# Placing the last slots' sums and output pieces anew, six probability tiles, and group statistics in the dense bank

**Profiler page.** The page is one execution under the profiler, slowest core; times in us unless marked ns, Lnnn a source line. Parts: engine busy times, 40 slices in busy tenths (PEclk is TensorE's granted clock), DMA queues, the critical chain, the costliest instruction groups (busy, mean ns, idle before and its releaser), DMA issues.

```text
span 2111.2 us, 31126 instructions
## 1 busy us (share of the span) xinstructions
PE 2073.6 (98%) x10552; PEld 1148.2 (54%) x10552; DVE 1698.3 (80%) x2896; ACT 1248.4 (59%) x2321; POOL 1790.4 (85%) x567
## 2 busy tenths in 40 slices
PE   6999999999999999999999999999999999999998
PEld 3455555555555555555555555555555555556542
DVE  5888888888888788888888888888888888887881
ACT  2556666565665656656565565655656566566563
POOL 2688888898898898888898888988988988888995
PEclk9999999999999999999999999999999999999998
DMA  4342233432224332234422334322243322333210
GB/s 127 61 101 55 54 74 81 101 76 58 64 66 101 81 89 48 59 88 101 101 56 57 75 81 101 76 77 51 60 101 81 94 42 61 86 81 81 58 41 23
DMA packets 208668, 156.45 MB, mean 74 GB/s; under 512 B 166528, under 2 KB 166784, under 8 KB 208512
## 3 DMA queue, kind: packets, MB, share of 16 engines
q1 hardware_dynamic: 207936, 152.91, 32.1%
q10 hardware_dynamic: 576, 1.57, 0.3%
HBM read 36.39 MB, written 16.78 MB: 25 GB/s over the span
## 4 chain that ended last, share of the span: by engine, by line
PE 93%; POOL 4%; DVE 1%; ACT 1%; issue 0%; DMA 0%; SPq 0%; ACTq 0%; POOLq 0%; DVEq 0%
PE ps_t L391 24%; PE ps_m L416 21%; PE ps_v L437 21%; PE ps_d L459 10%; PE ps_m L451 6%; PE ps_d L474 5%; PE ps_d L467 5%; POOL acc L876 3%; DVE raw_max L708 1%; ACT pt L626 1%; PE ps_m L467 0%; PE ps_m L459 0%; PE ps_t L482 0%; DMA par<-pars_dram 0%; ACT xn L658 0%
## 5 line engine op out<-in xcount | busy, mean ns | idle before, releaser
L626 ACT ACTIVATE pt<-ps_t 128x512 f32<-128x512 f32 x2048 | 1121.9, 599 | 799.0 <-PE ps_t L391 783.5
L708 DVE TENSOR_REDUCE raw_max<-ps_m 128x1 f32<-128x512 f32 x2048 | 1336.6, 686 | 294.4 <-PE ps_m L416 292.2
L876 POOL TENSOR_TENSOR acc<-acc,pt 128x2048 f32<-128x2048 f32 x317 | 1450.4, 4576 | 43.9 <-ACT pt L626 1.6
L416 PE MATMUL ps_m<-ks,qs 96*128 96x512 f32 x2048 | 985.8, 482 | 9.3 <-DVE raw_max L708 7.0
L391 PE MATMUL ps_t<-qs,ks 97*128 97x512 f32 x2048 | 841.8, 412 | 5.7 <-ACT pt L626 3.5
L391 PEld LDWEIGHTS ps_t<-qs,ks 97*128 97x128 f32 x2048 | 389.4, 190 | 369.9 <-issue 219.6
L437 PE MATMUL ps_v<-pt,v 128*32 128x512 f32 x4096 | 494.2, 599 | 0.0
L416 PEld LDWEIGHTS ps_m<-ks,qs 96*128 96x128 f32 x2048 | 388.3, 190 | 178.7 <-DVE raw_max L708 106.2
L876 POOL TENSOR_TENSOR acc<-pt 128x2048 f32<-128x2048 f32 x64 | 293.2, 4581 | 221.7 <-ACT pt L626 221.7
L459 PE MATMUL ps_d<-xn,wq 128*128 128x512 f32 x500 | 256.8, 596 | 5.7 <-ACT xn L658 5.7
L437 PEld LDWEIGHTS ps_v<-pt,v 128*32 128x32 f32 x4096 | 116.4, 109 | 256.9 <-issue 179.2
(11 more groups left out here) (49 smaller groups left out, 533.4 us busy)
## 6 DMA issues: line engine op xcount, KB each, us to landing
qs<-stage_qh SPq DMA_DIRECT2D x256, 128.0 KB, 2.4
ks<-stage_kh SPq DMA_DIRECT2D x248, 128.0 KB, 2.4
qs<-stage_ql SPq DMA_DIRECT2D x128, 128.0 KB, 2.4
qs<-neg_max SPq DMA_DIRECT2D x1024, 0.5 KB, 2.0
ks<-stage_kl SPq DMA_DIRECT2D x124, 128.0 KB, 2.4
xn<-x_dram SPq DMA_DIRECT2D x16, 512.0 KB, 4.2
res<-x_dram SPq DMA_DIRECT2D x16, 512.0 KB, 4.7
between<-res SPq DMA_DIRECT2D x32, 256.0 KB, 2.3
```

The costliest lines, as they stand in the source:

```text
L416: pe.matmul(ps_m[max_bank(u)][:, :], qs[b][0:KROWS, h, c:c + P], ks[b][0:KROWS, h, kf * HALF:(kf + 1) * HALF], start=True, stop=True).then ...
L626: act.activation(pt[t % 4][:, h, :], ps_t[score_bank(s.g, u)][:, :], ACT.Exp, scale=SCALE).then_inc(exp_done, 1)
L708: dve.tensor_reduce(raw_max[:, e % 2, t, kf:kf + 1], ps_m[max_bank(u)][:, :], AX.X, ALU.max)\
L876: pool.tensor_tensor(acc[hf][:, :, :], a[:, :, :], pt[t % 4][:, :, :], ALU.add).then_inc(pool_added, 1)
```

**Old kernel.**

| what | value |
|---|---|
| device time, median of 3 (lowest to highest) | 2117.92 us (2113.89 to 2124.2) |
| the profiled execution's own time, its span | 2112.97 us, 2111.2 us |
| PE (matmul) busy | 2073.6 us, 98% |
| DVE busy | 1698.3 us, 80% |
| ACT busy | 1248.4 us, 59% |
| POOL busy | 1790.4 us, 85% |
| chain that ended last | PE 93%, POOL 4%, DVE 1%, ACT 1% |
| granted TensorE clock, 2060 to 2080 us | 0.74 (it was 1.00 from 2040 to 2060 us) |
| one addition on POOL (128x2048), mean | 4.58 us |

**Reference program.**

```python
xn = group_norm(x, 32 groups) * gamma + beta
qkv = einsum('bchw,oc->bohw', xn, w_qkv) + b_qkv
q, k, v = split(qkv, per head)                    # 8 heads of 32 channels, 1024 positions
m = softmax(einsum('bhcs,bhct->bhst', q * s, k * s), axis=-1)   # s = 32 ** -0.25
a = einsum('bhst,bhct->bhcs', m, v)
out = x + einsum('bchw,oc->bohw', a, w_proj) + b_proj
```

**Change tried.** The change has five parts.

- `pt` has six buffers instead of four (a 128x128 identity, which nothing read, is dropped with its load).
- GpSimd adds up 6, 6 and 4 tiles in the last three half slots instead of 7, 7 and 4; TensorE's sums take the remaining ones.
- The last half slot's sums are split: tiles 4 and 5 and `acc` at unit 59, tiles 6 and 7 after the last unit, each ahead of its product with the values.
- The first half (kt = 0) of the last two output pieces is computed at units 60 and 61, one in `ps_d` and one in a free bank of `ps_m`; only kt = 1 is left for the end.
- Group statistics of the image after next (14 times in the loop) go through `ps_d` at unit 52, between two outputs of the projections, instead of through a bank of the ring `ps_t` at unit 51. The projection at unit 54 waits until ScalarE has read them (`gm_done`). The score ring then no longer skips a bank.

```diff
-ADDS = POOLED - 1
-POOLED_LAST = 4
+POOLED_END = (6, 6, 4)
+TILES = 6
+SUMS_AT_END = 11
-GN_AT = 51
+GN_AT = 52
+HALVES = NH * SLOTS
+END = HALVES - len(POOLED_END)
+def pooled_in(half):
+    return POOLED if half < END else POOLED_END[half - END]
+def summed_at(half):
+    hf = half % NH
+    return half // NH + hf, (SUMS_AT if half < END else SUMS_AT_END) + (1 - hf) * UNITS // NH
...
-        pt = [sb(f"pt{b}", [P, HG, HALF]) for b in range(4)]
+        pt = [sb(f"pt{b}", [P, HG, HALF]) for b in range(TILES)]
+        last_bank = ps_m[(MAX_PLACE["sums", HALVES - 1] + 1) % RING]
+        def tile_of(half, t):
+            return pt[(NT * half + t) % TILES]
...
             def scores_t(s, u, has_third):
-                after_stats = u - GN_AT if s.g == 1 else 0
-                if after_stats == RING:
-                    if has_third:
-                        pe.wait_ge(gm_done, s.j + 3)
-                elif not (isinstance(s.n, int) and UNITS * s.n + u < RING):
-                    back = RING - 1 if 0 < after_stats < RING else RING
-                    pe.wait_ge(exp_done, UNITS * s.n + u - back + 1)
+                if UNITS * s.n + u >= RING:
+                    pe.wait_ge(exp_done, UNITS * s.n + u - RING + 1)
...
+            def sums(half, tiles, first=True, last=True):
+                place = MAX_PLACE["sums", half]
+                if first:
+                    max_bank_free(place)
+                for k, t in enumerate(tiles):
+                    if t == POOLED_TILES:
+                        pe.wait_ge(pool_added, added(half, pooled_in(half) - 1))
+                    else:
+                        pe.wait_ge(exp_done, HG * (NT * half + t + 1))
+                    tile = acc[half % NH] if t < 0 else tile_of(half, t)
                     for h in range(HG):
-                        mm = pe.matmul(ps_m[bank][HD * h:HD * (h + 1), :], ones[:, :], tile[:, h, :],
-                                       start=(k == 0), stop=(k == len(tiles) - 1))
+                        mm = pe.matmul(ps_m[place % RING][HD * h:HD * (h + 1), :], ones[:, :], tile[:, h, :],
+                                       start=first and k == 0, stop=last and k == len(tiles) - 1)
...
-            def project_out(piece, kt):
+            def project_out(piece, kt, bank=ps_d):
...
                     if part == 0:
-                        if r:
+                        if s.g == 1 and s.n + 3 < SLOTS and step == STATS_BEFORE:
+                            pe.wait_ge(gm_done, s.j + 3)
+                        elif r:
                             pe.wait_ge(qkl_done, 4 * (s.n + 2) + r)
...
+                    if not has_next and u == LAST_SUMS_AT:
+                        sums(HALVES - 1, (*range(POOLED_END[-1], NT - 2), POOLED_TILES), last=False)
...
                     if s.g == 1 and has_third and u == GN_AT:
-                        pe.wait_ge(exp_done, UNITS * s.n + u - 1)
-                        group_stats(s.j + 2, ps_t[stats_bank()])
+                        pe.wait_ge(qkl_done, 4 * (s.n + 2) + STATS_BEFORE - 4)
+                        group_stats(s.j + 2, ps_d)
+                    if not has_next and u == LAST_KT0_AT:
+                        pe.wait_ge(proj_done, 4 * (BLOCKS - 1) + CT)
+                        pe.wait_ge(norm_done, HALVES - 2)
+                        project_out(CT, 0)
+                    if not has_next and u == LAST_KT0_AT + 1:
+                        max_bank_free(MAX_PLACE["sums", HALVES - 1] + 1)
+                        project_out(CT + 1, 0, last_bank)
...
             last = plain(SLOTS - 1)
-            for done in range(NT - PV_TILES, NT):
-                weighted_values(last, NH - 1, done)
-            sums(last, NH - 1, UNITS * SLOTS, sums_bank(0), POOLED_LAST)
-            for piece in range(CT, CT * NH):
-                pe.wait_ge(proj_done, 4 * (BLOCKS - 1) + piece)
-                if piece == CT:
-                    pe.wait_ge(norm_done, NH * SLOTS)
-                for kt in range(CT):
-                    project_out(piece, kt)
+            for t in range(NT - PV_TILES, NT):
+                sums(HALVES - 1, (t,), first=False, last=t == NT - 1)
+                weighted_values(last, NH - 1, t)
+            pe.wait_ge(norm_done, HALVES)
+            project_out(CT, 1)
+            project_out(CT + 1, 1, last_bank)
...
             def exp(s, u):
-                    act.wait_ge(pv_done, NT * half + t - 3)
-                    if t >= 4:
-                        act.wait_ge(pool_added, ADDS * half + max(1, t - 4))
-                    elif t + 4 < POOLED:
-                        act.wait_ge(pool_added, ADDS * (half - 1) + t + 4)
+                    act.wait_ge(pv_done, before + 1)
+                    old, k = divmod(before, NT)
+                    if k < pooled_in(old):
+                        act.wait_ge(pool_added, added(old, max(1, k)))
                     else:
-                        act.wait_ge(sum_ready, half)
+                        act.wait_ge(sum_ready, old + 1)
...
+LAST_SUMS_AT = 59
+LAST_KT0_AT = 60
+STATS_BEFORE = 6
```

More of the change, by code:

```diff
@@ L70, with added @@
 LOOPS = (SLOTS - 4) // LOOP_SLOTS
+HALVES = NH * SLOTS
+END = HALVES - len(POOLED_END)
+def pooled_in(half):
+    return POOLED if half < END else POOLED_END[half - END]
+def added(half, k):
+    return sum(pooled_in(h) - 1 for h in range(half)) + k
+def summed_at(half):
+    hf = half % NH
+    return half // NH + hf, (SUMS_AT if half < END else SUMS_AT_END) + (1 - hf) * UNITS // NH
 class Slot:
@@ L107, in row_at, with max_ring @@
     return NT * slot_n + e
[L110 to L137, removed]
+def max_ring():
+    order = [("max", w) for w in range(AHEAD)]
+    for n in range(SLOTS):
+        for u in range(UNITS):
+            w = UNITS * n + AHEAD + u
+            if w < UNITS * SLOTS:
+                order.append(("max", w))
+            order += [("sums", half) for half in range(max(0, NH * n - 1), NH * n + NH) if summed_at(half) == (n, u)]
+    order.append(("sums", HALVES - 1))
+    return order
+MAX_RING = max_ring()
+MAX_PLACE = {use: place for place, use in enumerate(MAX_RING)}
 def dense_at(u, later=0):
@@ L147, in dense_at, with attention_layers @@
     return step, int(part > 0)
-def attention_layers(nc, x, w_qkv, w_proj, pars, bias_v, bias_proj, ident_in, group_in, out):
+def attention_layers(nc, x, w_qkv, w_proj, pars, bias_v, bias_proj, group_in, out):
     nc.disable_value_cache = True
@@ L170, in attention_layers @@
         bp = sb("bp", [P, CT])
-        ident = sb("ident", [P, P])
         group = sb("group", [P, P])
@@ L302, in _ @@
             sp.dma_start(group[:, :], group_in).then_inc(loaded, 16)
-            sp.dma_start(ident[:, :], ident_in).then_inc(loaded, 16)
             load_weights(0)
@@ L378, in scores_t, with max_bank_free @@
                 hf, t, h = u // (NT * HG), u // HG % NT, u % HG
-                after_stats = u - GN_AT if s.g == 1 else 0
-                if after_stats == RING:
-                    if has_third:
-                        pe.wait_ge(gm_done, s.j + 3)
-                elif not (isinstance(s.n, int) and UNITS * s.n + u < RING):
-                    back = RING - 1 if 0 < after_stats < RING else RING
-                    pe.wait_ge(exp_done, UNITS * s.n + u - back + 1)
+                if UNITS * s.n + u >= RING:
+                    pe.wait_ge(exp_done, UNITS * s.n + u - RING + 1)
                 if t == 0:
                     pe.wait_ge(row_loaded[h], ROW_DMAS * (NH * s.n + hf + 1))
-                pe.matmul(ps_t[score_bank(s.g, u)][:, :], ks[s.qk][0:KROWS + 1, h, t * P:(t + 1) * P],
+                pe.matmul(ps_t[(UNITS * s.n + u) % RING][:, :], ks[s.qk][0:KROWS + 1, h, t * P:(t + 1) * P],
                           qs[s.qk][0:KROWS + 1, h, hf * HALF:(hf + 1) * HALF],
                           start=True, stop=True).then_inc(st_ready, 1)
+            def max_bank_free(place):
+                if place >= RING:
+                    kind, number = MAX_RING[place - RING]
+                    if kind == "max":
+                        pe.wait_ge(max_done, number + 1)
+                    else:
+                        pe.wait_ge(norm_done, number + 1)
             def scores_for_max(slot_n, slot_qk, u):
@@ L402, in scores_for_max @@
                     pe.wait_ge(staged[h], 16 * STAGE_DMAS * (n + 1))
[L404 to L414, removed]
+                place = MAX_PLACE["max", UNITS * n + w]
+                max_bank_free(place)
                 c = hf * HALF + t * P
-                pe.matmul(ps_m[max_bank(u)][:, :], qs[b][0:KROWS, h, c:c + P],
+                pe.matmul(ps_m[place % RING][:, :], qs[b][0:KROWS, h, c:c + P],
                           ks[b][0:KROWS, h, kf * HALF:(kf + 1) * HALF],
@@ L437, in weighted_values @@
                     mm = pe.matmul(ps_v[HD * h:HD * (h + 1), :], v[s.v][:, t, c:c + HD],
-                                   pt[t % 4][:, h, :], start=(t == 0), stop=(t == NT - 1))
```

(86 more changed lines are left out.)

**Effect.** The edit hardly moved the run time (-0.33%).

| | before | after |
|---|---|---|
| device time, median of 19 (lowest to highest) | 2117.92 us (2113.25 to 2124.2) | 2111.61 us (2107.08 to 2117.49) |
| ratio to before, 95% interval | | 0.9967 [0.9956, 0.9978] |
| span of the profiled execution | 2111.2 us | 2115.0 us |

What follows compares the result with a forecast made beforehand. TensorE, busy 98% of the span, was taken as the bound. 4.4 + 3.3 - 0.9 - 1.5 = 5.3 us saved, plus about 1 us of smaller waits, gave 2111.5 us as likeliest, range 2104 to 2118.

Steps and rivals of the forecast that it cites:

- the middle of the last slot: 2064.12 to 2083.03 us, where exponentials waited for GpSimd's additions: 18.9 us would become 14.5, 4.4 saved.
- the end: After the last exponential: output pieces' 7.0 us become about 3.3, early passes cost 2.0; with 0.7 us of filled waits, 3.3 saved.
- One term of the same stretch: In the last slot's slow stretch, 2.6 us for one half's sums and one output piece, beside 11.0 and 0.9.
- one more tile of sums in the half slot before the last two: TensorE's sums in that half slot take one more tile, a cost of 0.9 us.
- the two additions fewer: Last slot: two GpSimd additions fewer and two more tiles remove the exponentials' wait, within the 4.4 us saved.
- smaller waits ahead of the last slot's middle: Before 2060 us, smaller waits for GpSimd go away, about 1 us gained.
- The statistics: Group statistics, 14 times in the loop: a wait one matmul earlier in TensorE's order, 0.1 us more each, 1.5 in all.
- The rival: Units 52 to 54: each of 14 statistics stops TensorE over a microsecond, 14 to 20 us; slower by over 0.5%: 0.05.

**Why the forecast time came out, and which step of it was wrong.**

The forecast was 2111.5 us, within 0.5% of before; 2111.61 us were measured, 6.3 us or 0.33% under the 2117.92 us of before, with 4.7 to 9.3 us as the interval. That the two agree to 0.1 us is luck. The forecast's largest term, the middle of the last slot, was mis-sized by about 3 us, and the traces find only 3.3 us of gain past the first exponential.

**The gain has two main causes, the new end and the two more buffers, and two parts of the change cost time.** With the last half's sums and the last two output pieces put back behind the last exponential, and all else as changed, the kernel took 2114.77 us instead of 2111.61, its last slot took 75.3 us to the end instead of 70.1, and the time from the last exponential to the end was 19.2 us instead of 10.4. The forecast gave the end 3.3 us. The traces give it 2.8 to 5.2 us, and the spread is the clock: behind the stand for the division the two matmuls of one output piece took 2.0 us where the granted clock was 1.00 and 3.5 to 3.8 us where it was 0.54 or 0.50. The new end leaves two matmuls there instead of four, so it also has less that can meet the low clock.

The buffers show when the former 7, 7 and 4 additions are kept: with four buffers the kernel took 2114.59 us and its last slot 70.8 us, with six 2110.4 and 67.0 us. That is 3.8 us in the last slot, from one trace each, and part of it is again the clock (0.72 and 0.89 in units 32 to 47). Against this the fewer additions cost 1.6 us and the new place of the group statistics 2.2 us.

**The middle of the last slot was the wrong step.** The forecast said that its stretch of 18.9 us, in which exponentials waited for GpSimd's additions and the granted clock was 0.74, would become 14.5 us, 4.4 saved, when the wait was gone. It took 17.2 and 17.4 us in two traces of the kernel after, against 18.9 and 18.0 in two of before: 1.2 us saved on average. The wait was as the forecast had it. With four buffers the second sums of the last slot began 37.1, 37.1 and 37.2 us after its first exponential, though the low clock fell at other places in each, and with six buffers and the same additions they began after 34.1. One trace of before shows only 0.83 us of idle time for that wait, since TensorE had been slowed by the low clock and came late itself; another, in which the low clock came later, shows 1.83 and 2.11 us.

What failed is the clock: the forecast priced what remained at the full clock, as if the low clock were a result of the wait. After the change no exponential of the last slot waits for an addition, and the granted clock over the stretch was still 0.82 and 0.81. An estimate from these rows: 0.82 over 17.2 us is 3.1 us lost against a clock of 1.00, which leaves 14.1 us, close to the 14.5 that was forecast. In the kernel with only the statistics put back, whose last slot is the same program up to unit 51, the clock was 0.89 over the stretch and it took 16.0 us.

Why the clock falls there isn't shown. In each of the eight traces units 32 to 47 have a granted clock of 0.72 to 0.89, while the units ahead of them ran at 1.00. The row maxima have ended at unit 23, so each weight load of a score waits some 0.30 us for an exponential to free its bank; but units 24 to 31 have the same waits and ran at 1.00. The traces with four buffers had 0.73, 0.81 and 0.72, those with six 0.80 to 0.89, so the wait may have had a part. The Trainium skill, "TensorE: Matmul & The Clock Gate", under "A second HAM failure mode: psum-queue depth-cycling" (HAM is its name for the block that sets the clock), tells of a kernel in which "the PE micro-idles between MM groups frequently enough" that the clock swings. The traces here have such short waits, 0.30 us again and again, and a clock between 0.72 and 0.89, but no run tests whether the one brings the other.

One term of the same stretch was also too small. The forecast put 2.6 us beside two plain intervals of 5.5 us for one half's sums and one output piece; the trace of before gives two tiles' sums of 0.87 us and two matmuls of 0.86, 3.5 us. That did no harm, because the output piece's matmuls fill waits: eight units, one product with the values and the piece took 6.0 us together at the full clock.

**The fewer additions were charged rightly for one half slot and credited wrongly for the other.** The forecast paid 0.9 us for one more tile of sums in the half slot before the last two, and 0.87 us was measured. But it took the two additions fewer, together with the tiles, as what frees the exponentials. With 7, 7 and 4 additions and six buffers the kernel took 2110.4 us, and its last slot 67.0 us; with 6, 6 and 4 additions and only the statistics put back it was 68.6 us, at the same granted clock of 0.89 in units 32 to 47. So the additions cost 1.6 us. The buffers do it alone there, if only just: GpSimd's sum was ready 0.1 us before TensorE took it. The forecast's 1 us for smaller waits ahead of the last slot's middle, for which it gave no row, was there as well: slot 0 took 56.0 to 56.8 us with six buffers and 57.3 to 58.0 with four, slots 29 and 30 took 0.2 us less, and units 0 to 15 of the last slot took 14.7 us instead of 15.1 or 15.2 with the same additions.

**The statistics cost somewhat more than was said.** The forecast had 0.1 us more for each of 14, 1.5 in all, because the new wait stands one matmul earlier in TensorE's order. It read about 0.3 us lost at each before, from a row in which the weight load stands for 0.57 us. The matmul engine itself stood for 0.14 us at each before and for 0.29 after (0.44 at one of the 14), 0.15 more. The slots with statistics went from 64.34 to 64.46 or 64.49 us, and with the statistics alone put back to 64.31; slots 1 to 28 take 2.2 us less then. The rival, a stop of over a microsecond at each, didn't come.

**The sum.** From the first exponential on, the two traces of before take 2047.2 and 2045.1 us, those of after 2043.7 and 2042.0: 3.3 us less on average, with 4.0 in the last slot, 1.1 in slot 0, 0.2 in slots 29 and 30 and 2.0 given back in slots 1 to 28 (0.4 of them from one slot of one trace, 65.36 us instead of 64.49). The times say 6.3 us, at least 4.7. What the traces lack stays open. All executions whose clock was recorded have a mean granted clock of 0.9937 in before (50 of them) and 0.9955 in after (27); by an estimate, 0.0018 of 2115 us, that is some 4 us, but it doesn't say where in the execution. The time to the first exponential went from 64.0 to 71.9 us over eight traces whose programs differ there only in one small load that nothing reads, and whether its average moved can't be read from eight.

**What to carry to other kernels.**

When a slow stretch shows both a wait and a low granted clock, don't price the wait by the idle time in its own row: a slowed engine comes late and hides it (0.8 us in one trace, 1.8 and 2.1 in another). Compare when the work behind the wait begins, in several executions; here it began 37.1 to 37.2 us after the slot's start as long as there were four buffers. And don't credit the clock with the wait, unless a run with the wait removed shows 1.00. Work that hangs on the last result should be split so that only what truly needs it stands behind it; here that alone was worth 3 to 5 us. And when two remedies for one wait are put in together (more buffers, less work on the slow engine), try each alone: here the buffers gave 3.8 us and the other cost 1.6.

**What the runs showed of the hardware.**

The start of one and the same program took 64.0 or 71.9 us to its first exponential, which is larger than the whole effect under study; spans of single traces are no measure of a change of 0.3%, stages are. Past the start the loop repeats itself closely: in two traces of the kernel before, slots 1 to 28 took 1791.05 and 1790.70 us, so that 0.15 us in a slot, 14 times, could be read from the traces while no comparison of times could see it. The end doesn't repeat: the granted clock of the same units of the last slot was 0.73 and 0.81 in two executions of the kernel before, and two matmuls behind the division took 2.0 or 3.5 us.
